# Self-attention of a fused transformer block: values copied straight into both halves, another order of products, alternating halves

## The chip, the core and the metric

The kernel runs on one core of a Trainium2 chip, as one launch. The metric is the time on the device in microseconds; of several runs the median counts. The core has TensorE (PE; its weight loads are listed apart as PEld), VectorE (DVE), ScalarE (ACT), GpSimd (POOL) and SyncE (SP), which issues most of the DMAs. Each engine works through its own queue in order; semaphores make one wait for another.

## The reference, cut to what matters

x has 16 sequences of 64 tokens with 256 features, 1024 tokens in all. Four steps each add to x: a cross-attention to a context, a ternary feed-forward, a second cross-attention, and the block below, gated. The change concerns its first half.

```python
xn = _rmsnorm(x, w_ln1)
q = (xn @ Wq.T).reshape(b, s, 16, 16); k = ...; v = ...
attn = jnp.einsum('bqhd,bkhd->bhqk', q, k) / 4
attn = softmax(where(causal, attn, -inf))
h = jnp.einsum('bhqk,bkhd->bqhd', attn, v).reshape(b, s, hid)
x = residual + h @ Wo.T
xn = _rmsnorm(x, w_ln2)
# router: 2 of 8 experts for each token, then the experts' SiLU networks
```

## The kernel before, in words

All is written out engine by engine in `build`: the order in which a line stands in an engine's function is the order of its queue. Tokens are cut into 8 tiles of 128 (two sequences each), numbered t.

**Values.** TensorE makes the values in four banks of PSUM (R[0] to R[3]), two tiles in each (lines 732 to 740). ScalarE copies each bank to `v_sb` (1126). The context products of a sequence want its values twice: `vexp[0:64]` holds the first head of each pair, `vexp[64:128]` the second, whichever partition half the sequence's tokens stood in. So TensorE multiplies `v_sb` by a permutation that swaps the halves (746), and ScalarE (1132, 1133, 1136) and VectorE (1441) fill `vexp` from `v_sb` and from the swapped banks. TensorE waits for all of this (748, 749) before its loop.

**Loop over tiles on TensorE** (809 to 841). Iteration t transposes the probabilities of tile t into R[0] and R[1] (817); ScalarE copies these out (1153, 1154); 32 passes of 16 products make the context in R[2] with a column of row sums (832). The scores of tile t+2 follow: four products of an identity with the causal mask open the four banks of Y (718), 16 products of 32 rows and 64 columns add the scores (725). VectorE takes row maxima and subtracts (1419, 1424), ScalarE takes the exponential (1121). VectorE divides the context by its sums (1500, 1503). TensorE transposes the context (`self_out`, 758), ScalarE copies it (1157), TensorE multiplies by Wo (`self_proj`, 766), VectorE adds it to the residual x1 (`self_add`, 1448). x1 is transposed (775), copied (`x_out`, 1145) and multiplied by the router's weights (`route`, 782).

**Routing.** VectorE copies the logits (1452), picks two experts (`top_two`), TensorE counts the tokens ahead (`ranks`), VectorE turns that to slots (`slots`), for groups of 3, 2, 1, 1 and 1 tiles. GpSimd then scatters each tile's rows twice by these slots (`scatter`, 1749): 16 indirect DMAs, in order. When all have landed SP loads the experts' rows (314), and 23 blocks of the expert loop follow (871, 891).

`swap` is the permutation, `ident` and `ident_b` are identities, `causal` is the mask, which repeats after 64 rows.

Of the kernel before, what the change touches and what calls it, by code (L numbers as in the profile page):

```python
# [29 lines left out]
P = 128  # L30
# [24 lines left out]
def build(nc, a):  # L55
    with ExitStack() as ctx:
# [129 lines left out]
        v_sb = reg_c[:, 3072:5120].rearrange("p (t n) -> p t n", t=NT)  # L186
# [16 lines left out]
        logit_at = [R[0][:, 0:NE]] * (NT - 2) + [Y[2][:, 0:NE], Y[3][:, 0:NE]]  # L203
# [4 lines left out]
        hT_at = [R[3][:, 0:DM]] * (NT - 1) + [Y[3][:, 0:DM]]  # L208
        x1T_at = [R[3][:, DM:2 * DM]] * (NT - 1) + [Y[1][:, 0:DM]]

        def f(ap):
# [22 lines left out]
            "aw_high", "aw_low", "qk2_mm", "q2", "k2", "v2_mm", "v2", "vs_a", "vs_v",  # L234
# [189 lines left out]
        def _(pe):  # L424
# [284 lines left out]
            def self_scores(t):  # L709
# [7 lines left out]
                for r in range(4):  # L717
                    pe.matmul(Y[r][:, 0:DM], ident_b[:, :], causal[:, :].unsqueeze(1).broadcast_to([P, 4, SQ]),
                              start=True, stop=False, skip_group_check=True)
# [24 lines left out]
            for g in range(4):  # L744
                pe.wait_ge(S["v2"], g + 1)
                pe.matmul(R[g][:, :], swap[:, :], v_sb[:, 2 * g:2 * g + 2, :].rearrange("p t n -> p (t n)"),
                          start=True, stop=True).then_inc(S["v2_mm"], 1)
# [3 lines left out]
            def self_out(t):  # L751

                pe.wait_ge(S["h2"], t + 1)
                if 1 <= t < NT - 1:

                    pe.wait_ge(S["x2"], t)
# [52 lines left out]
            for t in range(NT):  # L809
# [12 lines left out]
                if t >= 2:  # L822
                    x1_transposes(t - 2)
                if t >= 1:
                    self_out(t - 1)
# [3 lines left out]
                for b in range(2):  # L829
                    for g in range(8):  # L830
# [5 lines left out]
                if t >= 2:  # L836
                    route(t - 2)
                if t + 2 < NT:
                    self_scores(t + 2)
                if t >= 1:  # L840
                    self_proj(t - 1)

            self_out(NT - 1)
            x1_transposes(NT - 2)
            self_proj(NT - 1)
            route(NT - 2)
            ranks(2)
# [68 lines left out]
        def _(act):  # L916
# [206 lines left out]

            for g in range(4):
                act.wait_ge(S["v2_mm"], g + 1)
                copy(v_sb[:, 2 * g:2 * g + 2, :].rearrange("p t n -> p (t n)"), R[g][:, :]).then_inc(S["v2"], 1)
                if g == 1:
                    self_exp(0)
            act.wait_ge(S["zeroed"], 1)
            act.wait_ge(S["v2"], 4)  # L1130
            v_all = v_sb[:, :, :].rearrange("p t (g r d) -> p t g r d", g=8, r=2)
            copy(vexp[0:64, 0:NB:2, :, 0:AD], v_all[0:64, :, :, 0, :])
            copy(vexp[64:128, 1:NB:2, :, AD:2 * AD], v_all[64:128, :, :, 1, :])
            for g in range(4):
                act.wait_ge(S["v2_mm"], 4 + g + 1)
                copy(vexp[0:64, 4 * g + 1:4 * g + 4:2, :, 0:AD], v_parts(R[g])[0:64, :, :, 0, :]).then_inc(S["vs_a"], 1)
# [13 lines left out]
            for t in range(NT + 1):  # L1150
                if t < NT:
                    act.wait_ge(S["pt2_mm"], t + 1)
                    copy(pt2[t % 2][:, 0:512], R[0][:, :])
                    copy(pt2[t % 2][:, 512:1024], R[1][:, :]).then_inc(S["pt2"], 1)
# [3 lines left out]
                if t >= 2:  # L1158
                    x_out(t - 2)
                if t + 1 < NT:  # L1160
                    self_exp(t + 1)
# [39 lines left out]
        def _(dve):  # L1201
# [225 lines left out]
            dve.wait_ge(ld["small"], SMALL)  # L1427
            link(dve.tensor_reduce(in_pair[:, :], head_mask[:, :].rearrange("p (g j) -> p j g", j=2), AX.X, ALU.add))
# [10 lines left out]
            for g in range(4):  # L1439
                dve.wait_ge(S["v2_mm"], 4 + g + 1)  # L1440
                dve.tensor_copy(vexp[64:128, 4 * g:4 * g + 3:2, :, AD:2 * AD],
# [51 lines left out]
            for t in range(NT):  # L1493
                if t + 1 < NT:
                    self_softmax(t + 1)
                if t == 7:
                    slots(1)
                dve.wait_ge(S["av2_mm"], t + 1)
# [352 lines left out]
```

## Time and profile before

| | |
|---|---|
| runs, median (lowest to highest) | 670.0 us (668.82 to 672.41) |
| the profiled execution's own time | 665.28 us |
| its span | 663.5 us |
| granted TensorE clock, mean | 0.972 |
| busy in the span: PE, DVE, ACT, POOL | 88%, 54%, 49%, 39% |
| HBM traffic | 56.72 MB read, 16.74 MB written |

Times in the profile count from the span's start. A share of busy time is a mean over stages with different limits, so the stage of the change (some 439 to 507 us) has to be read by itself. A PEld row is a weight load, which can run ahead of the product; a product in a 4-byte type shows as two passes (x32 for 16). In a timeline's row stand start, length, engine, line, operation and tiles; a bracket gives idle time before it and what ended it.

### The profile page before, as it was taken

To read this page: it belongs to the slowest core of one execution; us is meant where nothing else is said; L and a number is where in the kernel's file an instruction comes from. 1 tells how busy PE (TensorE), PEld (TensorE's weight loads), DVE (VectorE), ACT (ScalarE), POOL (GpSimd) and SP (SyncE) were. 2 spreads that over 40 slices of the span, in tenths; PEclk is the share of its full clock that TensorE was granted. 3 is DMA by queue.
4 is the path that set the end of the run, shared out by engine and by line. 5 is a ranking of instruction groups with operands and counts; after the bars stand their busy time and mean duration, and the time that the engine had idled before them with its cause. 6 is when DMAs were issued, how large, how long until landed. Compare 5 with 4: busy or idle time off the path is not lost.

```text
span 663.5 us, 12918 instructions
## 1 busy us (share of the span) xinstructions
PE 585.1 (88%) x5046; PEld 482.6 (73%) x5046; DVE 359.8 (54%) x759; ACT 324.4 (49%) x686; POOL 261.1 (39%) x362
## 2 busy tenths in 40 slices
PE   1798999999999988798999996888983999999990
PEld 0687999999998876687888885767771566666660
DVE  5457767767767668454555455555663333222224
ACT  2588877878877346454444432254441322333310
POOL 3354555555544222125222224800066344444430
PEclk9999999999999989999999999799995999999995
DMA  8999100000300004000000000011045489988925
GB/s 325 351 309 315 66 2 1 1 2 1 144 1 1 2 1 159 1 2 1 1 0 0 0 1 1 1 58 40 2 136 215 150 307 325 321 318 314 313 84 198
DMA packets 30053, 74.20 MB, mean 112 GB/s; under 512 B 3408, under 2 KB 20176, under 8 KB 26288
## 3 DMA queue, kind: packets, MB, share of 16 engines
q1 hardware_dynamic: 26800, 67.29, 29.9%
q0 software_dynamic: 1872, 5.13, 2.0%
q10 hardware_dynamic: 1328, 1.05, 0.5%
q8 instruction: 36, 0.59, 0.4%
q14 instruction: 17, 0.14, 0.1%
HBM read 56.72 MB, written 16.74 MB: 111 GB/s over the span
## 4 chain that ended last, share of the span: by engine, by line
PE 70%; DVE 13%; POOL 6%; ACT 5%; issue 3%; DMA 3%; SPq 0%; POOLq 0%; DVEq 0%; ACTq 0%
PE banks L871 12%; PE bank L427 6%; PE bank L891 5%; PE bank L461 5%; PE bank L429 5%; PE bank L428 5%; PE banks L427 5%; PE banks L428 4%; PE banks L429 4%; POOL rnorm L1661 3%; PE bank L497 3%; PE bank L659 2%; PE bank L832 2%; DVE norm_buf L1314 2%; DVE sumsq L1310 2%
## 5 line engine op out<-in xcount | busy, mean ns | idle before, releaser
L1637 POOL TENSOR_TENSOR probs<-probs,srec 128x512 f32<-128x512 f32 x32 | 33.4, 1043 | 102.2 <-DVE srec L1403 72.4
L1314 DVE TENSOR_TENSOR norm_buf<-norm_buf,rnorm 128x512 f32<-128x512 f32 x64 | 42.7, 688 | 48.7 <-POOL rnorm L1661 48.7
L1283 DVE TENSOR_TENSOR act_r<-bank,act_r 128x512 fp32r<-128x512 f32 x64 | 41.0, 683 | 43.5 <-ACT act_r L919 43.4
L427 PE MATMUL banks<-w_r,act_r 128*128 128x256 f32 x192 | 58.5, 305 | 3.8 <-POOL w_r L1643 3.4
L1661 POOL TENSOR_TENSOR rnorm<-sumsq_eps,neg_half 128x4 f32<-128x4 f32 (+1 forms) x48 | 58.8, 1224 | 3.8
L1176 ACT ACTIVATE ctxT<-banks,row_rstd 128x512 f32<-128x512 f32 x23 | 15.8, 687 | 83.4 <-PE banks L871 83.4
L919 ACT ACTIVATE qT<-bank 128x512 f32<-128x512 f32 (+1 forms) x41 | 23.1, 563 | 65.1 <-PE bank L429 64.6
L428 PE MATMUL banks<-w_r,act_r 128*128 128x256 f32 x192 | 54.1, 282 | 0.0
L429 PE MATMUL banks<-w_r,act_r 128*128 128x256 f32 x192 | 54.0, 281 | 0.0
L919 ACT ACTIVATE norm_buf<-bank 128x512 f32<-128x512 f32 x64 | 38.4, 599 | 28.3 <-PE bank L429 28.3
L1778 POOL DMA_INDIRECT results<-kT,send_to x23 | 25.4, 1104 | 67.0 <-issue 46.7
L1310 DVE TENSOR_REDUCE sumsq<-reg_e 128x4 f32<-128x512 f32 x64 | 42.8, 670 | 11.4 <-ACT reg_e L994 11.4
L871 PE MATMUL banks<-reg_c,reg_e 128*128 128x512 f32 x96 | 46.8, 613 | 0.6 <-DVE reg_e L1571 0.6
L1657 POOL TENSOR_TENSOR sumsq_eps<-sumsq,eps 128x4 f32<-128x4 f32 (+1 forms) x48 | 18.7, 390 | 63.3 <-DVE sumsq L1310 63.3
L497 PE MATMUL bank<-ident,norm_buf 128*128 128x128 f32 x256 | 39.2, 281 | 3.7 <-DVE norm_buf L1314 2.6
L427 PEld LDWEIGHTS banks<-w_r,act_r 128*128 128x128 f32 x192 | 36.4, 190 | 6.6 <-issue 4.1
L1580 DVE SCALAR_TENSOR_TENSOR ctx_tok<-banks,row_rstd,ctxT 128x512 f32<-128x512 f32 x23 | 17.3, 751 | 42.4 <-PE banks L871 42.4
L919 ACT ACTIVATE kT<-bank 128x256 f32<-128x256 f32 (+1 forms) x87 | 38.7, 444 | 3.1 <-PE bank L881 3.1
L919 ACT ACTIVATE act_r<-bank 128x512 fp32r<-128x512 f32 x64 | 34.7, 598 | 11.1 <-PE bank L461 11.1
L461 PE MATMUL bank<-probsT,ctx_tok 64*128 64x128 f32 x512 | 37.2, 285 | 1.9 <-ACT probsT L919 1.7
L461 PEld LDWEIGHTS bank<-probsT,ctx_tok 64*128 64x128 f32 x512 | 31.2, 187 | 9.6 <-issue 7.9
L994 ACT ACTIVATE reg_e<-bank 128x512 f32<-128x512 f32 x64 | 38.1, 595 | 0.0
(291 smaller groups left out, 1669.1 us busy)
## 6 DMA issues: line engine op xcount, KB each, us to landing
reg_c<-in_gu SPq DMA_DIRECT2D x12, 1024.0 KB, 5.4
rows<-reg_e SPq DMA_DIRECT2D x1, 10320.0 KB, 40.2
reg_c<-in_dn SPq DMA_DIRECT2D x12, 512.0 KB, 6.6
reg_d<-in_gu SPq DMA_DIRECT2D x6, 1024.0 KB, 5.7
reg_e<-in_gu SPq DMA_DIRECT2D x5, 1024.0 KB, 5.8
reg_c<-in_wo SPq DMA_DIRECT2D x2, 2048.0 KB, 12.1
reg_d<-in_dn SPq DMA_DIRECT2D x6, 512.0 KB, 7.0
reg_d<-rows SPq DMA_DIRECT2D x23, 129.0 KB, 2.8
```

The source lines that it names most:

```text
L427: pe.matmul(out, lh, rh, start=start, stop=False, skip_group_check=True)
L428: pe.matmul(out, lh, rl, start=False, stop=False, skip_group_check=True)
L429: return pe.matmul(out, ll, rh, start=False, stop=stop, skip_group_check=True)
L461: ins = pe.matmul(banks[b][:, P * j:P * (j + 1)], ctx_tok[r, 4 * n.half() + j, :], pT[r, j, :], start=True, stop=True)
L497: ins = pe.transpose(bank[:, P * g:P * (g + 1)], raw[:, j, g, :], ident[:, :])
L871: ins = pe.matmul(bank[:, :], xgT[i % 4][:, P * k:P * (k + 1)], w[:, :, m, k, :], start=k == 0, stop=k == KC - 1)
L919: return act.activation(out, in_, ACT.Copy)
L994: act.activation(squares[:, j % 2, :, :].rearrange("p g d -> p (g d)"), bank[:, :], ACT.Square, scale=float(HD) ** -0.5).then_inc(L0["squa ...
L1283: dve.tensor_tensor(ac_l[:, :, t:t + 4, half].rearrange("p h t q -> p t h q"), bank[:, :].rearrange("p (t h q) -> p t h q", t=4, h=2), f(a ...
L1310: dve.tensor_reduce(sumsq[:, j, :], squares[:, j % 2, :, :], AX.X, ALU.add).then_inc(L0["sumsq"], 1)
L1314: dve.tensor_tensor(raw[:, j, :, :], raw[:, j, :, :], rnorm[:, j, :].unsqueeze(2).broadcast_to([P, 4, HD]), ALU.mult).then_inc(L0["scaled" ...
L1661: pool.tensor_tensor(rnorm[:, j:j + n, :].rearrange("p j g -> p (j g)"), sumsq_eps[:, j:j + n, :].rearrange("p j g -> p (j g)"), neg_half[ ...
```

## The change

- The values go from the banks straight into `vexp`, from either partition half into either half: ScalarE and VectorE take two copies of each bank. The swap products, `v_sb` and its copies are gone.
- TensorE's loop: `self_proj(t - 1)` stands right behind the transposes; `x1_transposes(t - 1)` and `self_out(t)` stand at the end of iteration t. ScalarE's copies of the transposed context and of x1 stand ahead of the big copies; on VectorE the residual sum stands ahead of the context's division. The tail is reordered to match.
- The context products take the two sequences of a tile in turn, product by product, and so alternate the output's partition halves.
- The four mask products use 64 rows each, the upper and the lower half in turn. For that VectorE copies two blocks within `ident_b`.

```diff
@@ self_scores, on TensorE
                 for r in range(4):
-                    pe.matmul(Y[r][:, 0:DM], ident_b[:, :], causal[:, :].unsqueeze(1).broadcast_to([P, 4, SQ]),
+                    d = slice(64 * (r % 2), 64 * (r % 2 + 1))
+                    pe.matmul(Y[r][:, 0:DM], ident_b[d, :], causal[d, :].unsqueeze(1).broadcast_to([64, 4, SQ]),
                               start=True, stop=False, skip_group_check=True)
...
-            for g in range(4):
-                pe.wait_ge(S["v2"], g + 1)
-                pe.matmul(R[g][:, :], swap[:, :], v_sb[:, 2 * g:2 * g + 2, :].rearrange("p t n -> p (t n)"),
-                          start=True, stop=True).then_inc(S["v2_mm"], 1)
@@ loop over tiles, on TensorE
                 if t == 7:
                     ranks(1)
-                if t >= 2:
-                    x1_transposes(t - 2)
+                    route(5)
                 if t >= 1:
-                    self_out(t - 1)
+                    self_proj(t - 1)
                 if t == 5:
                     ranks(0)
                 pe.wait_ge(S["pt2"], t + 1)
-                for b in range(2):
-                    for g in range(8):
+                for g in range(8):
+                    for b in range(2):
...
-                if t >= 2:
+                if 2 <= t < 7:
                     route(t - 2)
                 if t + 2 < NT:
                     self_scores(t + 2)
+                if t == 7:
+                    ranks(2)
                 if t >= 1:
-                    self_proj(t - 1)
-
-            self_out(NT - 1)
-            x1_transposes(NT - 2)
+                    x1_transposes(t - 1)
+                self_out(t)
+
             self_proj(NT - 1)
             route(NT - 2)
-            ranks(2)
             x1_transposes(NT - 1)
@@ values, on ScalarE
+            act.wait_ge(S["zeroed"], 1)
             for g in range(4):
                 act.wait_ge(S["v2_mm"], g + 1)
-                copy(v_sb[:, 2 * g:2 * g + 2, :].rearrange("p t n -> p (t n)"), R[g][:, :]).then_inc(S["v2"], 1)
+                copy(vexp[0:64, 4 * g:4 * g + 4:2, :, 0:AD], v_parts(R[g])[0:64, :, :, 0, :])
+                copy(vexp[64:128, 4 * g:4 * g + 4:2, :, AD:2 * AD], v_parts(R[g])[0:64, :, :, 1, :]).then_inc(S["vs_a"], 1)
                 if g == 1:
                     self_exp(0)
-            act.wait_ge(S["zeroed"], 1)
-            act.wait_ge(S["v2"], 4)
...
@@ values and identity, on VectorE
             dve.wait_ge(ld["small"], SMALL)
+            dve.tensor_copy(ident_b[0:64, 64:128], ident_b[0:64, 0:64])
+            dve.tensor_copy(ident_b[64:128, 0:64], ident_b[64:128, 64:128])
...
-                dve.wait_ge(S["v2_mm"], 4 + g + 1)
-                dve.tensor_copy(vexp[64:128, 4 * g:4 * g + 3:2, :, AD:2 * AD],
+                dve.wait_ge(S["v2_mm"], g + 1)
+                dve.tensor_copy(vexp[0:64, 4 * g + 1:4 * g + 4:2, :, 0:AD], v_parts(R[g])[64:128, :, :, 0, :])
+                dve.tensor_copy(vexp[64:128, 4 * g + 1:4 * g + 4:2, :, AD:2 * AD],
                                 v_parts(R[g])[64:128, :, :, 1, :]).then_inc(S["vs_v"], 1)
@@ loop over tiles, on VectorE
                 if t + 1 < NT:
                     self_softmax(t + 1)
+                if t >= 1:
+                    self_add(t - 1)
                 if t == 7:
                     slots(1)
+                    take_logits(5)
+                    top_two(2)
                 dve.wait_ge(S["av2_mm"], t + 1)
...
-                if t >= 2:
+                if 2 <= t < 7:
                     take_logits(t - 2)
...
-                if t >= 1:
-                    self_add(t - 1)
```

Some banks of the last tiles move too (`logit_at`, `hT_at`), so that nothing is overwritten.

TensorE's queue in one iteration of the loop, before; it begins with the transposes of the probabilities (`reg_b`), then come x1's (`reg_a`), the context's (`norm_buf`), the context products (`reg_d`), the router (`wr_raw`), masks, scores, and the output product (`ctxT`):

```order
L817 MATMUL bank<-ident,reg_b 128x128 x8
L775 MATMUL bank<-ident,reg_a 128x128 x2
L758 MATMUL bank<-ident,norm_buf 128x128 x2
L832 MATMUL bank<-reg_d,probs 64x34 x16
L782 MATMUL bank<-wr_raw,qT 128x8 x2
L718 MATMUL banks<-causal,ident_b 128x256 x4
L725 MATMUL banks<-reg_e,qT 64x128 x16
L766 MATMUL bank<-reg_a,ctxT 128x256 x2
```

The same in the changed kernel, whose line numbers differ by a few:

```order
L813 MATMUL bank<-ident,reg_b 128x128 x8
L762 MATMUL bank<-reg_a,ctxT 128x256 x2
L827 MATMUL bank<-reg_d,probs 64x34 x16
L778 MATMUL bank<-wr_raw,qT 128x8 x2
L718 MATMUL banks<-causal,ident_b 128x256 x4
L725 MATMUL banks<-reg_e,qT 64x128 x16
L771 MATMUL bank<-ident,reg_a 128x128 x2
L754 MATMUL bank<-ident,norm_buf 128x128 x2
```

The output product has moved up behind the transposes, and the two pairs of transposes from there to the end.

VectorE's queue in iteration 4, before, ahead of the choice of experts that ends it: maximum, subtraction, reciprocal, division (`norm_buf`), logits and residual sum (`reg_a`):

```order
L1419 TENSOR_REDUCE row_max<-banks 128x16
L1424 TENSOR_TENSOR reg_b<-banks,row_max 128x1024
L1500 RECIPROCAL row_rec<-bank 128x16
L1503 TENSOR_TENSOR norm_buf<-bank,row_rec 128x256
L1452 COPY logits<-bank 128x8
L1448 TENSOR_TENSOR reg_a<-bank,reg_a 128x256
```

And in the changed kernel:

```order
L1408 TENSOR_REDUCE row_max<-banks 128x16
L1413 TENSOR_TENSOR reg_b<-banks,row_max 128x1024
L1440 TENSOR_TENSOR reg_a<-bank,reg_a 128x256
L1496 RECIPROCAL row_rec<-bank 128x16
L1501 TENSOR_TENSOR norm_buf<-bank,row_rec 128x256
L1444 COPY logits<-bank 128x8
```

The residual sum has moved from behind the logits to ahead of the reciprocal.

## Rows read from the trace of the kernel before

**Rows 1.** Chain of waits that ended last: start us, us, what.

```profile
503.37 3.49 DMA rows<-reg_a,slot
```

**Rows 2.** Stretch of one iteration: length, busy PE, PEld, DVE, ACT, POOL; granted clock; DMA.

```profile
464.43:471.00 6.57, 5.83 (x88) 5.00 (x88) 3.53 (x7) 3.09 (x8) 0.00 (x0) 1.00 0.01 2
```

**Rows 3.** Timeline, from the keys to the first transposes of the loop.

```profile
430.67 2.58 DVE L1433 TENSOR_TENSOR reg_e<-bank,in_pair 128x1024 f32<-128x1024 f32 x2 [2.67 <-PE bank L429]
...
439.05 0.60 ACT L919 ACTIVATE reg_c<-bank 128x512 f32<-128x512 f32 x1 [0.84 <-PE bank L429]
...
440.02 0.30 PEld L746 LDWEIGHTS bank<-reg_c,swap 128*128 128x128 f32 x2 [0.17 <-issue]
...
443.76 0.43 DVE L1441 COPY reg_d<-bank 64x256 f32<-64x256 f32 x1 [0.43 <-PE bank L746]
...
444.26 0.86 PEld L817 LDWEIGHTS bank<-ident,reg_b 128*128 128x128 f32 x8 [1.36 <-ACT reg_d L919]
```

**Rows 4.** Timeline, from the context products of tile 3 to those of tile 4.

```profile
464.43 1.73 PEld L832 LDWEIGHTS bank<-reg_d,probsT 128*64 128x64 f32 x32 [0.98 <-ACT probsT L919]
...
466.21 0.52 PEld L782 LDWEIGHTS bank<-wr_raw,qT 128*128 128x128 f32 x4
...
466.57 0.42 PEld L718 LDWEIGHTS banks<-causal,ident_b 128*128 128x128 bf16 x4
466.61 0.42 DVE L1503 TENSOR_TENSOR norm_buf<-bank,row_rec 128x256 f32<-128x256 f32 x1
466.68 0.60 PE L718 MATMUL banks<-causal,ident_b 128*128 128x256 bf16 x4
...
467.20 0.45 PEld L725 LDWEIGHTS banks<-reg_e,qT 32*64 32x64 f32 x32 [0.21 <-issue]
...
467.82 0.73 PEld L766 LDWEIGHTS bank<-reg_a,ctxT 128*128 128x128 f32 x4 [0.17 <-issue]
...
468.58 1.01 PEld L817 LDWEIGHTS bank<-ident,reg_b 128*128 128x128 f32 x8
...
469.33 1.21 DVE L1419 TENSOR_REDUCE row_max<-banks 128x16 f32<-128x1024 f32 x1
469.56 0.25 PEld L775 LDWEIGHTS bank<-ident,reg_a 128*128 128x128 f32 x2
...
469.78 0.25 PEld L758 LDWEIGHTS bank<-ident,norm_buf 128*128 128x128 f32 x2
...
470.58 1.22 DVE L1424 TENSOR_TENSOR reg_b<-banks,row_max 128x1024 f32<-128x1024 f32 x1
...
471.00 1.74 PEld L832 LDWEIGHTS bank<-reg_d,probs 128*64 128x64 f32 x32 [0.97 <-ACT probs L919]
```

**Rows 5.** Timeline of weight loads, scores of the second cross-attention and the next product.

```profile
325.77 1.01 PEld L659 LDWEIGHTS bank<-ctxT,qT 128*64 128x64 f32 x32
326.85 0.19 PEld L427 LDWEIGHTS bank<-xT_h,w_r 128*128 128x128 f32 x1
```

**Rows 6.** Waits by line, 431 to 510 us: total, times, longest.

```profile
PEld banks L725 <- issue: 1.7, 8, 0.2
```

**Rows 7.** Timeline of the last iterations and the scatters.

```profile
475.15 1.01 PEld L817 LDWEIGHTS bank<-ident,reg_b 128*128 128x128 f32 x8
...
483.48 1.25 POOL L1749 DMA_INDIRECT rows<-reg_a,slot  x1 [51.56 <-DVE slot L1491]
...
487.37 1.01 PEld L817 LDWEIGHTS bank<-ident,reg_b 128*128 128x128 f32 x8
...
492.29 0.42 DVE L1503 TENSOR_TENSOR norm_buf<-bank,row_rec 128x256 f32<-128x256 f32 x1
...
493.84 0.16 DVE L1461 MAX8 top<-logits 128x8 f32<-128x8 f32 x1
...
494.78 0.17 DVE L1475 TENSOR_REDUCE mine_sum<-mine 128x8 bf16<-128x16 bf16 x1
...
499.59 0.95 POOL L1749 DMA_INDIRECT rows<-reg_a,slot  x1 [0.72 <-DVE slot L1491]
```

## What I expect of it

> **What bounds the kernel now.** I read the chain of waits in order of time first, then the busy time by stretches, then the timeline around the self-attention. The chain runs through TensorE from the start of that stage to its end; after that through the 16 scatters of rows, the last of which starts at 503.37 us and takes until the rows can be read back [rows 1]. The expert loop hangs on these rows and is not touched. So the stage is worth what it brings the last scatter forward.
>
> Within one iteration TensorE is busy for 5.83 of 6.57 us, VectorE for 3.53, ScalarE for 3.09, and the granted clock is 1.00, 2.4 GHz [rows 2]. The timeline of that iteration, read by its weight loads (PEld), gives what the 6.57 us consist of [rows 4]: context products 1.78 (464.43 to 466.21), router product 0.36, masks 0.63, scores 0.62, output product 0.76, and 2.42 from the start of the transposes (468.58) to the next context products (471.00). The sum is 6.57. In the 2.42 TensorE works for 0.98 on the transposes and twice 0.22 on x1's and the context's own; the rest is the wait for ScalarE's two copies out of PSUM.
>
> **The values, copied straight.** Before, the values are done when ScalarE starts its last copy of them at 439.05; TensorE then starts the swaps at 440.02, and the transposes of iteration 0 at 444.26, when the last copies (443.76 + 0.43) have ended [rows 3]. The four swaps go. Instead ScalarE and VectorE take two copies each of a bank as soon as it is done. A copy of that shape is 0.43 on VectorE; after the last bank two make 0.86, so 439.91, which is before TensorE ends the scores of iteration 1 (at 440.02 it was free for the swap). The transposes start at about 440.02: **4.24 us** earlier. A copy that changes the partition half is in no row. If it cost nothing more, the 4.24 stand; if twice as much, 0.75 are lost. I take the same price, because the nearest row has the same shape and source. The two copies of 64x64 within the identity stand on VectorE ahead of the keys' masks. There VectorE waits for TensorE, 2.67 us at 430.67 [rows 3], which hides them; without that cover they would cost under 0.86, two copies of the larger shape.
>
> **Context products on alternating halves.** 32 passes take 1.78 us now; first the 16 that write one partition half, then those for the other. The scores of the second cross-attention are the nearest row: also 32 passes with weights of 128x64, but they change the half with each product, and they take 1.08 (325.77 to 326.85) although each streams 64 columns and not 34 [rows 5]. I take 1.08, so 0.70 less per iteration. The bounds are 1.78 (no gain) and the pace of the score products, 0.62 for 32 passes [rows 4], which would save 1.16.
>
> This is where a rule speaks against the change: the Trainium skill, "TensorE: Matmul & The Clock Gate", under Part 3's "The mechanism", says that a weight load overlaps a running matmul only where the row group differs. Here both halves use all 128 rows. By that rule the order of halves brings nothing and the sum ends at rival A's time; the trace disagrees with it, with 34 ns per pass in the row just named against 56 in the context products.
>
> **Masks on alternating halves.** The scores' first pass comes 0.52 after the masks' first (466.68 to 467.20) [rows 4]. The four weight loads, which keep step with the passes, are listed with 0.42 from the first one's start to the last one's end, so the change of tile shape costs an estimated 0.10. With two 64-row halves at a time the masks take half of 0.42, and one more change of shape stands ahead of them: 0.63 - 0.21 + 0.10 = 0.52. Bounds: 0.42 (no further change of shape seen), and 0.84 (no overlap and 0.21 more, the idle time that the weight loads show at each of 8 such changes [rows 6]).
>
> The Trainium skill, "TensorEngine Tiling (Array Packing)", "Key Properties", says that a change of the tiling mode drains TensorE. The trace agrees in that the 0.21 comes at each change; taken at that price the masks would stay at 0.63 and the sum would be some 0.7 us poorer.
>
> **The new order.** The output product of the tile before goes behind the transposes, into the wait for the copies: 0.98 + 0.76 = 1.74 is still under 2.42, so its 0.76 are free. Its cover is that wait; without it the 0.76 return. Its own inputs, the context's transposed copy and x1's, are ScalarE copies that now stand ahead of the two big copies in the queue; they run while TensorE transposes (0.98), so I price them at nothing. x1's transposes and the context's own come out of the wait, to the end of the iteration: +0.44. The context's own now stands ahead of the next iteration's transposes and waits for VectorE's normalized context, which was ready at 467.03, 0.82 after the last weight load of the context products [rows 4], call it 0.87 with the signal. Behind those products TensorE has 0.36 + 0.52 + 0.62 + 0.22 = 1.72 of other work, so it doesn't wait, if VectorE is free: its softmax of the next tile (469.33 to 471.80, 2.47) and the residual sum now stand ahead. The scores end about 0.3 before the transposes start, so VectorE is done with both about 2.7 after that start; the context products end at 2.42 + 1.08 = 3.50.
>
> So an iteration becomes 2.42 + 1.08 + 0.36 + 0.52 + 0.62 + 0.44 = **5.44**, from iteration 2 to 5. Iteration 0 has no router product and one pair of transposes: 4.86. Iteration 1: 5.08. Iteration 6 has no scores, so it does wait for the context: 2.42 + 1.08 + 0.87 + 0.22 = 4.59. Sum to the transposes of iteration 7: 4.86 + 5.08 + 4 x 5.44 + 4.59 = 36.29, against 487.37 - 444.26 = 43.11 now [rows 3, 7]: **6.82 us** less.
>
> **The tail.** From the transposes of iteration 7 to the 13th scatter it is 12.22 now (487.37 to 499.59), 6.88 of that after the normalized context is ready (492.71) [rows 7]. In the new order VectorE has the residual sum of tile 6 (whose product ends about 2.9 after the transposes' start), slots, a copy and a choice of experts ahead of tile 7's context. The choice takes 1.11 (493.84 to 494.95) for six small operations, so about 0.19 each; four more are 0.75; with the sum's 0.42 and the context's own 0.7 the context is ready at 5.9, not 5.34. **0.6 us** are lost; bounds 0 and 1.5, as all of this work is in front or behind it.
>
> **Sum.** 4.24 + 6.82 - 0.6 = 10.5 us. The profiled execution took 665.28 us, so it would be 654.8. The median of the runs shown is 670.0, 4.7 above the profiled one, and against that I forecast **659.5 us**.
>
> **Rivals.**
> A. The halves don't overlap in the context products (other operands, 34 columns). Seven times 0.70 come back: 664.4. Against it stands the row of the scores; for it, that no row shows this shape alternating. Chance 0.08.
> B. The scatters' queue becomes the bound: 16 of them take 503.37 - 483.48 = 19.89 from first to last [rows 1, 7]. Now the first follows the transposes of iteration 5 (475.15) by 8.33. In the new order the slots no longer wait for a residual sum: the context of tile 5 is ready at 3.50 + 0.87 = 4.37, four small operations of 0.19 make 5.1, and with GpSimd's start I expect some 5.5. Those transposes start at 440.02 + 4.86 + 5.08 + 3 x 5.44 = 466.28; with 5.5 the last scatter could be issued at 491.7, before the 492.9 of my sum, so it doesn't bind. If it stays 8.33, it is 494.5, 8.9 earlier than now: 661.1. Chance 0.12.
> C. Slower. VectorE has not got softmax and sum (2.47 + 0.42) behind it when the context products end, so TensorE, whose queue now holds the next transposes behind the context's, waits for them in each iteration: 2.42 + 1.08 + 0.87 + 2.89 + 0.22 = 7.48. Seven make 52.4, 9.25 more than now; less 4.24, plus 0.6, it is 675.6. It decides once VectorE's softmax starts about 0.8 later than I work out. VectorE's 3.53 of work per iteration speak against it. Chance 0.03.
> D. A milder C: VectorE comes late by 2 us and not 2.89, so 1.2 of it are waited for in each of seven iterations, 8.4 in all: 667.9. The same speaks for and against it. Chance 0.07.
>
> **How the numbers follow.** The forecast has the remaining 0.70. A measurement of this kernel can tell about 0.5%, 3.35 us, from no change. The forecast, A and B are faster than that: 0.90; D is within it: 0.07; C is slower: 0.03. The low end is the forecast less seven times 0.33 (context products most of the way from 1.08 to the scores' pace), less 0.5 for the masks: 656.7, rounded to 656.0 for the median's own spread. The high end takes in A: 664.5.
>
> **What would show it.** Right: no swap; transposes of iteration 0 at about 440; 32 context passes in 1.1; iterations of 5.4; the normalized context ready before TensorE has issued the scores; last scatter near 493. Wrong: the context passes still at 56 ns each; a wait of TensorE for the normalized context in each iteration; a last scatter that follows the one before without a gap from the first on (B).

## The result, and the profile after

The changed kernel takes **654.54 us** (median of 4 runs, 654.14 to 654.86) against 670.81 us (668.82 to 672.41) of the kernel before, whose fourth run moved its median from 670.0: a ratio of 0.9766, 95% interval 0.9732 to 0.98. It is faster, as forecast, but 5.0 us below the forecast and 1.5 us below the range's low end.

The profiled execution of the changed kernel took 654.86 us. Against the 665.28 us of the one that the sum was made from, that is 10.4 us, and the sum said 10.5. The median fell by 16.3 us. So what the prediction got wrong is mainly how the one profiled execution stands to the usual ones. That the sum comes so close is partly luck, as the account below shows: errors of 1 us in its parts cancel.

The page of the changed kernel, busy time by engine:

```profile
span 653.1 us, 12908 instructions
PE 577.1 (88%) x5038; PEld 474.9 (73%) x5038; DVE 362.3 (55%) x765; ACT 321.9 (49%) x684; POOL 261.1 (40%) x362
```

The values, in the changed kernel's timeline (all engines, start and length in us), as answer to [rows 3]:

```profile
440.30 0.78 ACT L914 ACTIVATE reg_d<-bank 64x256 f32<-64x256 f32 x2 [0.35 <-PE bank L428]
440.30 0.43 DVE L1432 COPY reg_d<-bank 64x256 f32<-64x256 f32 x1 [0.57 <-PE bank L428]
...
440.74 0.43 DVE L1433 COPY reg_d<-bank 64x256 f32<-64x256 f32 x1
...
441.24 0.85 PEld L813 LDWEIGHTS bank<-ident,reg_b 128*128 128x128 f32 x8 [0.27 <-ACT reg_d L914]
```

No swap stands there any more. L1432 copies from the lower partition half into the upper one, L1433 stays in its half: both take 0.43. The transposes wait 0.27 for ScalarE's copies. From the last bank's copies to the transposes of iteration 0 it is 0.94 us (440.30 to 441.24), where it was 5.21 (439.05 to 444.26 [rows 3]). The stage itself began 1.25 us later than in the profile before.

One iteration by its weight loads, as answer to [rows 4]:

```profile
460.89 0.91 PEld L813 LDWEIGHTS bank<-ident,reg_b 128*128 128x128 f32 x8
461.97 0.73 PEld L762 LDWEIGHTS bank<-reg_a,ctxT 128*128 128x128 f32 x4 [0.17 <-issue]
463.21 1.01 PEld L827 LDWEIGHTS bank<-reg_d,probs 128*64 128x64 f32 x32 [0.51 <-ACT probs L914]
464.27 0.52 PEld L778 LDWEIGHTS bank<-wr_raw,qT 128*128 128x128 f32 x4
464.81 0.11 PEld L718 LDWEIGHTS banks<-causal,ident_b 64*128 64x128 bf16 x4
465.13 0.45 PEld L725 LDWEIGHTS banks<-reg_e,qT 32*64 32x64 f32 x32 [0.21 <-issue]
465.76 0.20 PEld L771 LDWEIGHTS bank<-ident,reg_a 128*128 128x128 f32 x2 [0.17 <-issue]
465.93 0.25 PEld L754 LDWEIGHTS bank<-ident,norm_buf 128*128 128x128 f32 x2
466.14 0.91 PEld L813 LDWEIGHTS bank<-ident,reg_b 128*128 128x128 f32 x8
```

From transposes to transposes it is 5.25 us, where it was 6.57. The output product (L762) runs in the wait for ScalarE's big copies, of which 0.51 is left. The context products take 1.06 (463.21 to 464.27), and the context's transposes (L754) wait for nothing.

Scatters on GpSimd, the three that waited for their slots and the last one, as answer to [rows 1, 7]:

```profile
471.47 1.25 POOL L1742 DMA_INDIRECT rows<-reg_a,slot  x1 [39.11 <-DVE slot L1483]
...
479.89 0.96 POOL L1742 DMA_INDIRECT rows<-reg_a,slot  x1 [0.85 <-DVE slot L1483]
...
489.32 0.95 POOL L1742 DMA_INDIRECT rows<-reg_a,slot  x1 [2.17 <-DVE slot L1483]
...
493.11 0.96 POOL L1742 DMA_INDIRECT rows<-reg_a,slot  x1 [0.30 <-issue]
```

GpSimd still waits for slots ahead of the 13th, by 2.17 us, so the queue doesn't bind. The last scatter starts at 493.11, forecast 492.9. The tail, from the transposes of iteration 7 (475.82) to the 13th scatter, took 13.50 us, where it was 12.22.

### The profile page after: what moved, and what is told of

It is laid out like the page before. It is cut to its first block, busy times and chain, and to the rows that moved or that the text cites. A ratio compares the mean times of both kernels' runs of the same rounds, so it can differ in the third digit from the quotient of the medians.

```text
span 653.1 us, 12908 instructions
## 1 busy us (share of the span) xinstructions
PE 577.1 (88%) x5038; PEld 474.9 (73%) x5038; DVE 362.3 (55%) x765; ACT 321.9 (49%) x684; POOL 261.1 (40%) x362
## 4 chain that ended last, share of the span: by engine, by line
PE 69%; DVE 13%; POOL 7%; ACT 5%; DMA 3%; issue 3%; SPq 0%; POOLq 0%; DVEq 0%; ACTq 0%
PE banks L866 12%; PE bank L426 6%; PE bank L886 5%; PE bank L460 5%; PE bank L427 5%; PE bank L428 5%; PE banks L426 5%; PE banks L427 4%; PE banks L428 4%; PE bank L496 3%; POOL rnorm L1654 3%; PE bank L658 2%; DVE norm_buf L1303 2%; DVE sumsq L1299 2%; PE bank L448 1%
## 5 line engine op out<-in xcount | busy, mean ns | idle before, releaser
L915 ACT ACTIVATE qT<-bank,gqk 128x256 f32<-128x256 f32 x64 | 30.8, 481 | 14.8 <-PE bank L496 13.8
```

## The experiments

**Theory 1**: the usual execution of the kernel before loses time because TensorE's granted clock falls to half, 1.2 GHz, in the loop, behind waits that the change removes. **Theory 2**, as experiments 10 to 12 test it: the excess of a usual execution is spread over many stretches, ahead of the loop and behind it too. The expectations of experiments 1 and 2 still have two theories in its place, 2 (longer over the whole program or ahead of this stage) and 3 (plain scatter). All ratios are to runs of the kernel before beside it.

**1. The kernel before, again.** No edit.

> The kernel before, unchanged, profiled once more. Theory 1: its profiled execution of 665.28 us was quicker than its runs (668.82 to 672.41) because TensorE's granted clock fell in the runs, and not in that profile, in a stretch that the change removes (the waits around the value swaps and in the loop, 439 to 500 us); then a new profile shows 668 to 672 us, a mean clock below 0.972, and a stretch at half clock there. Theory 2: the runs of before are longer over the whole program, or ahead of the self-attention; then the self-attention lasts 64 us again (439 to 503) and the added 4 to 6 us lie elsewhere. Theory 3: the profiled one was only the quickest of a scatter; a new one then falls anywhere from 665 to 672.

Measured: 671.24 us (668.19 to 673.02), ratio 1.0001 (0.998 to 1.0023). Its profile has a span of 671.3 us, 7.8 more than the first one: 2.8 at the loop's first transposes (447.10 for 444.26), 3.0 in the loop, 2.0 behind the last scatter. In the loop the clock was 0.83 over 440 to 460 us, where it had been 1.00. The 3.0 speak for theory 1, the 2.8 and 2.0 against it alone.

**2. The values alone.**

```diff
-                copy(v_sb[:, 2 * g:2 * g + 2, :].rearrange("p t n -> p (t n)"), R[g][:, :]).then_inc(S["v2"], 1)
+                copy(vexp[0:64, 4 * g:4 * g + 4:2, :, 0:AD], v_parts(R[g])[0:64, :, :, 0, :])
+                copy(vexp[64:128, 4 * g:4 * g + 4:2, :, AD:2 * AD], v_parts(R[g])[0:64, :, :, 1, :]).then_inc(S["vs_a"], 1)
...
-                pe.matmul(R[g][:, :], swap[:, :], v_sb[:, 2 * g:2 * g + 2, :].rearrange("p t n -> p (t n)"),
-                          start=True, stop=True).then_inc(S["v2_mm"], 1)
```

> The kernel before with the straight copies of the values alone. By the trace the first transposes start 4.2 us earlier and nothing behind them changes: 665.3 - 4.2 = 661.1 in an execution like the profiled one, 666 against runs of 670. Theory 1: if the clock falls because of the swaps' waits, the scatter goes with them and the runs come to 661 to 662. Theories 2 and 3: 666, with the scatter of before.

Measured: 664.09 us (662.67 to 664.86), ratio 0.9911 (0.9883 to 0.994), so 6.2 us for a term of 4.24. In its profile the loop starts at 441.55 and takes 59.14 us to the last scatter, its iterations at full clock. The median lies between the 661 to 662 of theory 1 and the 666 of the others, so it decides nothing; the term is read from the stretch, in experiment 6 as well.

**3. The change without alternating context products.**

```diff
-                for g in range(8):
-                    for b in range(2):
+                for b in range(2):
+                    for g in range(8):
```

> The changed kernel with the context products in the old order, first one half and then the other. The trace of the changed kernel has 1.01 to 1.06 us for the 32 passes, that of before 1.78, so 0.72 x 7 iterations come back: 659.6. A rival, that the wait for the normalized context or the scatters' queue already covers part of it, gives 657 to 658.

Measured: 661.19 us (660.52 to 662.24), 6.6 over the changed kernel. One iteration by its weight loads:

```profile
461.39 1.73 PEld L827 LDWEIGHTS bank<-reg_d,probsT 128*64 128x64 f32 x32 [0.51 <-ACT probsT L914]
463.17 0.52 PEld L778 LDWEIGHTS bank<-wr_raw,qT 128*128 128x128 f32 x4
```

The 32 passes take 1.78 us again, and an iteration 5.97 instead of 5.25: 0.72, the forecast term was 0.70. Rival A falls. The 6.6 us are not all of this: seven iterations bring 5.03 us, of which 3.45 reach the last scatter, because this execution's tail ran at full clock; the rest lies ahead of the loop (1.3) and behind the last scatter (2.0).

**4. The change with the masks over all 128 rows**, and without the two copies within the identity.

```diff
-                    d = slice(64 * (r % 2), 64 * (r % 2 + 1))
-                    pe.matmul(Y[r][:, 0:DM], ident_b[d, :], causal[d, :].unsqueeze(1).broadcast_to([64, 4, SQ]),
+                    pe.matmul(Y[r][:, 0:DM], ident_b[:, :], causal[:, :].unsqueeze(1).broadcast_to([P, 4, SQ]),
```

> The changed kernel with masks of 128 rows and without the two copies within the identity. Masks take 0.32 us per iteration in the changed kernel and 0.63 before, so 0.31 x 6 come back: 656.4. A rival, that they are covered, gives 654.5.

Measured: 656.92 us (655.65 to 657.49), 2.4 over the changed kernel. One iteration:

```profile
459.97 0.52 PEld L777 LDWEIGHTS bank<-wr_raw,qT 128*128 128x128 f32 x4
460.33 0.43 PEld L717 LDWEIGHTS banks<-causal,ident_b 128*128 128x128 bf16 x4
460.97 0.45 PEld L724 LDWEIGHTS banks<-reg_e,qT 32*64 32x64 f32 x32 [0.21 <-issue]
```

Router and masks take 0.36 + 0.64 here, 0.54 + 0.32 in the changed kernel: 0.14 an iteration, some 1.0 us over the loop. The rest of the 2.4 isn't the masks. In this profile the loop was even shorter (51.23 us to the last scatter, against 51.87, its tail nearly all at full clock), and the time lies behind the last scatter. The output product of tile 7, first in this kernel and then in the changed one, shows that clock:

```profile
483.77 1.13 PE L761 MATMUL bank<-reg_a,ctxT 128*128 128x256 f32 x4 [0.47 <-ACT ctxT L913]
482.43 2.08 PE L762 MATMUL bank<-reg_a,ctxT 128*128 128x256 f32 x4 [0.47 <-ACT ctxT L914]
```

**5. The new order alone**, in the kernel before: `self_proj(t - 1)` behind the transposes, `x1_transposes(t - 1)` and `self_out(t)` at the iteration's end, VectorE and ScalarE as in the change.

> The kernel before with the new order of the loop alone (output product behind the transposes, the two pairs of transposes ahead of them). By the sum: 0.76 us of output product hidden per iteration against 0.44 us for the pairs that come out of their cover, 0.32 x 7 = 2.2 us, less 0.6 to 1.3 us in the tail: 668.6 to 669.5 us, about 1 us under the before of the same call. Rival, the order hides the output product but VectorE's add and softmax then come late for the next scores (0.42 us an iteration): no gain or 1 us slower, 670 to 673 us.

Measured: 666.97 us (664.43 to 668.45), ratio 0.9942 (0.992 to 0.9963). Two transposes of its timeline:

```profile
468.90 0.90 PEld L817 LDWEIGHTS bank<-ident,reg_b 128*128 128x128 f32 x8
...
475.00 0.90 PEld L817 LDWEIGHTS bank<-ident,reg_b 128*128 128x128 f32 x8
```

6.10 us an iteration instead of 6.57: 0.47 for a term of 0.32. The wait for the copies begins 0.1 us earlier, and the pairs of transposes cost 0.38, not 0.44. The rival (no gain, 670 to 673 us) is refuted; the median is 1.6 us better than the low end of the expected 668.6 to 669.5.

**6. The change without the values** (swap and copies as before).

> The changed kernel with the values copied as before (through SBUF and the swap product); new order, masks and alternating context products stay. By the in-stage sum, the values are worth 4.3 us: 658.8 us. By theory 1 the swap's waits can bring the half clock back in the first iterations (3.0 us in the repeated run of before): 660 to 662 us.

Measured: 660.31 us (657.88, 658.94, 661.67, 662.57). The profiled one is that of 661.67:

```profile
447.94 1.52 PEld L832 LDWEIGHTS bank<-reg_d,probs 128*64 128x64 f32 x32 [1.41 <-ACT probs L919]
449.53 0.13 PEld L719 LDWEIGHTS banks<-causal,ident_b 64*128 64x128 bf16 x4
450.07 0.75 PEld L726 LDWEIGHTS banks<-reg_e,qT 32*64 32x64 f32 x32 [0.41 <-issue]
...
451.42 1.72 PEld L818 LDWEIGHTS bank<-ident,reg_b 128*128 128x128 f32 x8
```

Behind 1.41 us of waiting the clock falls within the first context products: scores 0.75 instead of 0.45, transposes 1.72 instead of 0.91. The loop starts 4.43 us later than in the changed kernel (445.67 to 441.24, with 0.89 and 0.90 as granted clock over 420 to 440 us): the values' term was 4.24. The wait alone does not bring the clock down: the changed kernel waits 1.42 us at the same place (443.51 us) and keeps 1.00 there. What this kernel has besides is the swaps and a wait ahead of the first transposes.

**7. The same with TensorE's waits filled** by products whose result nobody reads, ahead of the first transposes and in the first two iterations.

```diff
+            filler(R[0], 6)
             pe.wait_ge(S["vs_a"], 4)
...
+                if t <= 1:
+                    filler(R[2], 11 if t == 0 else 4)
                 pe.wait_ge(S["pt2"], t + 1)
```

> The changed kernel with the values copied as before, as in the run that took 657.9 to 662.6 us, with 6 products whose result nobody reads ahead of the first transposes, 11 ahead of the first context products and 4 in the next iteration. Theory 1: the runs near 662 us were those whose clock fell in the first iterations (2.7 us in the profiled one), so these go, and all runs lie at 657.5 to 660 us, 4.3 us behind the changed kernel. Rival: two groups 3 to 4 us apart as before.

Measured: 659.09 us (657.64 to 660.57). The two runs near 662 have no counterpart, and the profiled loop runs at 1.00. Theory 1 holds for these iterations, with few runs behind it.

**8 and 9. The kernel before with TensorE's waits filled**, in the first three iterations (3, 6, 3 and 3 products), then in all (6 ahead, 11, then 8 each).

> The kernel before with idle stretches of TensorE filled by products whose result nobody reads: 3 (of 128x256, about 0.15 us each) ahead of the first transposes, where it waited for the values (1.36 us), 6 ahead of the first context products (1.41 us of waiting), 3 in each of the next two iterations. No work is taken away. Theory 1, that the usual run of the kernel before loses time to a granted clock that falls behind these waits (0.68 over 450 to 460 us in the repeated run, 1.00 in the run profiled first): a median of 664 to 667.5 us, and 1.00 in that window. Rival, the loss arises upstream of the loop or by chance whatever TensorE does here: 669 to 672 us, and half clock in the same windows as often as before.

Measured: 668.95 us (665.6 to 671.08), ratio 0.9967 (0.9946 to 0.9988). The first iterations stayed at 1.00, but the clock fell from 469 to 472 us.

> The kernel before with idle TensorE filled in every iteration of the self-attention loop: 6 products whose result nobody reads ahead of the first transposes, 11 between the first transposes and the first context products, 8 in each later iteration (about 0.11 us each, in waits of 1.4 and some 1.0 us). With fewer of them, in the first three iterations alone, the first iterations kept the full clock, but a stretch at half clock came at 468 to 472 us, and the median fell by 1.6 us only. Theory 1 (waits of TensorE inside the loop are what the clock falls behind): no half clock between 445 us and the last scatter, loop of 59.1 to 59.6 us from the first transposes to the last scatter, median 666 to 668 us. Rival (the fall comes whatever TensorE does there): a stretch of 3 us is still there in half of the runs or more, 669 to 671 us.

Measured: 669.71 us (668.28 to 671.97), ratio 0.9991 (0.9969 to 1.0013). TensorE in stretches (busy time, instructions, granted clock, DMA share, GB/s):

```profile
440.00:460.00 20.00, 19.92 (x261) 1.00 0.22 79
460.00:480.00 20.00, 20.00 (x298) 1.00 0.01 2
480.00:500.00 20.00, 18.47 (x222) 1.00 0.34 103
```

The half clock is out of the loop, yet the median stays. In the time, theory 1's number fell, its rival's held, though not the rival's stretch at half clock. Part of that is the useless products' own cost: iterations take 6.64 instead of 6.57 us and the tail 13.03 instead of 12.22, so the loop lasts 60.20 us to the last scatter and not the expected 59.1 to 59.6. The rest shows that the loop is not the only place.

**10 to 13. The kernel before profiled three more times, the changed one once more.** No edit.

> The kernel before, unchanged, profiled again. Stretches of the first profiled execution: 444.3 us to the first transposes, 59.1 to the last scatter, 5.5 to the transposes of the rows, 137.8 to the last product's end, 16.8 to the end. Theory 1, the excess lies in the loop at half clock: 62 in the second stretch, the others within 0.5. Theory 2, it is spread over all stretches by where the clock falls: 445.7 or 447.1 in the first, 59 to 62 in the second, 5.5 to 7 in the third, about 139 in the fourth.

> As the last one: theory 1, 62 us in the second stretch and the others as profiled first; theory 2, 1 to 3 us in each of several stretches.

> As the last one: theory 1, 62 us in the second stretch and the others as profiled first; theory 2, 1 to 3 us in each of several stretches.

> The changed kernel, unchanged, profiled again. Its first profile: 441.2 us to the first transposes, 51.9 to the last scatter, 4.9 to the transposes of the rows. If the changed kernel's short spread (654.1 to 654.9 us) comes from a clock that falls at the same places each time: 441.2, 51.9 and 4.9 within 0.3 again, and half clock from 482 to some 502 us again. If the places move from run to run as in the kernel before: one of the stretches 1 us off or more.

Measured: 670.62, 670.99, 670.72 us; the changed kernel 658.5, beside 672.16 of the kernel before. TensorE in stretches, of the profile that the prediction was made from:

```profile
420.00:440.00 20.00, 20.00 (x174) 0.96 0.01 2
440.00:460.00 20.00, 16.57 (x222) 1.00 0.21 79
460.00:465.00 5.00, 4.26 (x65) 1.00 0.02 3
465.00:480.00 15.00, 13.76 (x213) 1.00 0.01 2
```

of the first of the three new ones:

```profile
420.00:440.00 20.00, 20.00 (x136) 0.90 0.00 1
440.00:460.00 20.00, 16.57 (x230) 1.00 0.23 80
460.00:465.00 5.00, 5.00 (x68) 0.67 0.02 3
465.00:480.00 15.00, 13.44 (x190) 1.00 0.00 1
```

and of the changed kernel's first:

```profile
420.00:440.00 20.00, 20.00 (x139) 0.90 0.01 2
440.00:460.00 20.00, 18.24 (x349) 1.00 0.22 80
460.00:465.00 5.00, 4.89 (x88) 1.00 0.01 3
465.00:480.00 15.00, 14.58 (x241) 1.00 0.16 55
480.00:500.00 20.00, 7.32 (x44) 0.55 0.77 250
```

Ahead of the loop the new profile was at 0.90 and not 0.96, and from 460 to 465 us at 0.67. All five stretches, in us, from the same events in every trace (first transposes of the loop, start of the last scatter, first transposes of the rows, end of the last product, end):

| | to the loop | to the last scatter | to the rows | to the last product | to the end | span |
|---|---|---|---|---|---|---|
| before, of the prediction | 444.26 | 59.11 | 5.52 | 137.80 | 16.81 | 663.5 |
| before, mean of the three | 445.57 | 60.70 | 6.28 | 138.87 | 17.62 | 669.0 |
| changed, first profile | 441.24 | 51.87 | 4.91 | 137.65 | 17.43 | 653.1 |
| changed, experiment 13 | 442.51 | 51.88 | 5.78 | 139.05 | 17.48 | 656.7 |

Theory 2 holds: the usual execution of the kernel before is 5.5 us longer, by 1.3, 1.6, 0.8, 1.1 and 0.8. The loop's 1.6 is one stretch at half clock; the three new profiles agree on it within 0.01. For the changed kernel the places move too: in experiment 13 the first stretch is 1.27 and the fourth 1.40 us longer than in its first profile, the loop the same.

The fourth stretch follows the clock behind the gathered rows. TensorE in stretches: the prediction's profile, the first of the three, the changed kernel's first:

```profile
510.00:515.00 5.00, 4.81 (x9) 0.63 0.03 12
515.00:520.00 5.00, 5.00 (x9) 0.53 0.00 0
500.00:505.00 5.00, 5.00 (x11) 0.75 0.00 0
```

Each is the stretch in which half clock ends. From the first transposes of the rows to that end it is 4.8 us in the first, 7.5, 6.6 and 6.9 in the three, 4.5 in the changed kernel's first and 7.3 in experiment 13. The fourth stretch is 137.8, 139.1, 138.7, 138.8, 137.7 and 139.1 us long: about half a microsecond for each microsecond at half clock. So its 1.1 is this.

The third stretch follows the landing of the last scatter. By the chain of waits it takes 3.49 us in the prediction's profile [rows 1], 3.72, 4.60 and 4.27 in the three, and in the changed kernel's first:

```profile
493.11 2.79 DMA rows<-reg_a,slot
```

Behind it follow some 2 us for the rows' own transfer in every one.

**14 to 16. The expert stage's start at full clock.** The changed kernel with products whose result nobody reads, first 56 behind the last rank product, then 73 and 5 more behind the first transposes of the rows, then 17 more in the tail.

```diff
             ins.then_inc(S["route_mm"], 1)
+            filler(73)
...
             row_transposes(0)
+            filler(5)
```

> The changed kernel with 56 products of 128x256 whose result nobody reads behind the last rank product, in the stretch of 9.1 us in which TensorE waits for the gathered rows. In the changed kernel the expert stage then starts at half clock for 4.5 us (498.0 to 502.5 us). Theory 1's mechanism (idle TensorE, then half clock, then time lost where TensorE bounds): the stage starts at full clock, 1.5 to 2.2 us gained, 652.3 to 653.2 us. Rival a, the start of the expert stage waits for weights or VectorE anyway: no change, 654.5 us. Rival b, the fillers run at half clock throughout (56 x 0.21 = 11.8 us against 9.1 us): up to 2.7 us slower, 657 us.

Measured: 655.43 us (654.88 to 657.6), ratio 0.9768 (0.9752 to 0.9785): no gain. The clock had risen at 492 us, but TensorE idled for 2.0 and 0.6 us behind the last of the 56, and from 499 us it was at 0.50 again.

> The changed kernel with 73 instead of 56 products whose result nobody reads while TensorE waits for the gathered rows, and 5 more behind the first transposes of the rows (wait of 0.61 us). With 56 the clock was up from 492 us on, but fell again at 499 us behind idle stretches of 2.0 and 0.6 us. Theory 1: with these filled the expert stage starts at full clock, 1.5 to 2.2 us gained: 652.4 to 653.2 us. Rival a, the clock falls all the same, or the expert stage waits for something else: 654.5 to 655.5 us.

Measured: 653.29 us (653.04 to 653.39), ratio 0.9757 (0.9724 to 0.979). The first expert products of this kernel:

```profile
498.53 0.38 PE L865 MATMUL bank<-ident,reg_d 128*128 128x128 f32 x2
498.75 0.71 PE L746 MATMUL banks<-causal,ident_b 128*128 128x256 bf16 x5
499.52 1.96 PE L871 MATMUL banks<-reg_c,reg_e 128*128 128x512 f32 x4
```

and of the changed kernel:

```profile
498.02 0.69 PE L860 MATMUL bank<-ident,reg_d 128*128 128x128 f32 x2 [9.11 <-DMA reg_d<-rows]
499.32 3.54 PE L866 MATMUL banks<-reg_c,reg_e 128*128 128x512 f32 x4 [0.61 <-DVE reg_e L1564]
```

The same four passes take 1.96 instead of 3.54.

> As the last one, with 8 + 2 + 4 + 3 more of these products in the waits of the loop's tail (1.00, 0.27, 0.47 us and ahead of the last transposes), where the changed kernel ran at half clock from 482 us on. Theory 1: the tail comes out 0.7 to 1.3 us shorter besides: 651.3 to 652.3 us. Rival, the clock falls there all the same because the tail holds too little work, or fillers delay the rank products: 0 to 1 us slower than the last one.

Measured: 654.1 us (652.27 to 656.13), ratio 0.9781 (0.9744 to 0.9818). The tail at full clock brought the last scatter 1.6 us forward (50.27 from the first transposes), but from there to the rows it took 7.05 us instead of 4.91. Loop and gathering together are 57.3 us, against 56.8.

**17 and 18. The changed kernel and the one with 73 + 5 products, five rounds side by side.**

> The changed kernel, unchanged, in five rounds. If its first four runs (654.1 to 654.9 us) were the usual ones: a median of 654 to 655.5 us and a ratio of 0.976 to 0.98. If they were quick ones: 655.5 to 658.5 us, a spread of 3 to 4 us, and a ratio of 0.978 to 0.983.

Measured: 654.36 us (653.27 to 654.53), ratio 0.9754 (0.9731 to 0.9777); stretches 440.37, 51.88, 4.90, 137.75, 17.40. So the first four runs were usual ones, and the single 658.5 was not; it ran on another chip than these five, and whether that matters isn't shown.

> The changed kernel with 73 + 5 products whose result nobody reads ahead of the expert stage, as in the run of 653.3 us. Its stretch from the first transposes of the rows to the last product was 135.8 us against 137.7 and 139.1 us in the two profiles of the changed kernel: 1.9 to 3.3 us under the changed kernel in this call. Rival, the gain is lost in a longer gathering of rows: within 1 us.

Measured: 653.1 us (651.77 to 654.35), ratio 0.9735 (0.9712 to 0.9759). The gain lies between the two expectations (1.9 to 3.3 us, or within 1). From the rows to the last product it is 135.76, 1.9 to 2.0 less than in the changed kernel's first and last profiles. Of that, 1.3 us arrive in the median, and the two intervals overlap: the stretch is shown, the gain of the whole is likely, not certain.

## Why the prediction was wrong in size, its mechanisms mostly right

**The step that failed** is the last one of the sum: "The median of the runs shown is 670.0, 4.7 above the profiled one, and against that I forecast 659.5". It took the profiled execution's distance to the median for something that both kernels share. Experiments 10 to 12 show what that distance consists of, and the table shows that the changed kernel's usual execution keeps only the part ahead of the loop and at the end. Against the usual one before, it gains 4.33 in the first stretch, 8.83 in the second, 1.37, 1.22 and 0.19 in the others, 15.9 us in all. The sum had 4.24, 6.22 and nothing. Against experiment 13, the one long execution of the changed kernel, the gain is 12.3 us: the loop's 8.8 stand in both comparisons, the rest moves with the places of half clock and the scatters' landing.

What the sum forecast for an execution like the profiled one, and what the changed kernel's first profile has in its place: 1.2 us more ahead of the loop and 0.6 more at the end, 1.0 less in the loop, 0.6 and 0.2 less in the two stretches behind it. The errors cancel to 0.1, so that 10.4 meets 10.5 is luck in part; for the 4.7 on top nothing was left, as the 1.2 and 0.6 are what this execution has of it, and they are in the 10.4 already.

- The half clock in the loop's iterations, 1.6 of the 8.83, is in four of five profiles of the kernel before and in no profile of a kernel that has the whole new loop and the straight values. That TensorE's waits bring it is supported by experiments 6, 7 and 9; but the profiled loops of experiments 2 and 5, with the old waits in whole or in part, didn't have it either, so where it falls may depend on when the loop starts, too. Its cause stays open.
- The 1.22 is the longer half clock at the start of the expert stage (7.0 us in the mean of the three, 4.5 in the changed kernel's first profile). The 1.37 is the later landing of the last scatter (4.20 and 2.79 us); why it lands later is not shown. Neither is certain to be the change's own: in experiment 13 the changed kernel lost 0.87 and 1.40 of them again.

**The terms.** Values: 4.27 us measured from the last bank's copies, 4.43 in experiment 6, forecast 4.24. A copy into the other partition half costs no more, as assumed.

Loop: 34.58 us from the first transposes to those of iteration 7 (441.24 to 475.82), forecast 36.29, so 1.7 better. An iteration has 5.25 and not 5.44 us:

- Context products 1.06, forecast 1.08. The rule that speaks against the change (the Trainium skill, "TensorE: Matmul & The Clock Gate", Part 3, "The mechanism") is not what these rows show: with all 128 rows in use for both halves, a pass takes 33 ns alternating and 56 ns in blocks (experiment 3).
- Masks 0.32, forecast 0.52, but the router's slot ahead of them grew from 0.36 to 0.54: together 0.14 gained, forecast 0.11. So something costs 0.18 ahead of the masks and not within them, where the further change of shape is. That fits the drain at a change of the tiling mode that the Trainium skill names ("TensorEngine Tiling (Array Packing)", "Key Properties"), and no run sets it apart from another cause. In iterations 0 and 1, where no router stands ahead of the masks, 0.22 are gained (4.44 us against 4.66 in experiment 4, and 4.71 against 4.93).
- Transposes to context products 2.32, forecast 2.42; the two pairs of transposes 0.38, forecast 0.44.

Tail: 1.28 us lost to the 13th scatter, forecast 0.6. The price was right in sign for another reason. The normalized context came 5.6 us after the transposes, forecast 5.9; but from 482 us on the clock was at half, and the output product of tile 7 took 2.08 us, where that of tile 6 took 1.11. The same tail at full clock (experiments 4 and 7) takes 11.90 us, 0.3 less than the old one's 12.22: the half clock costs 1.6, and the work put ahead of the context is more than made up. The loop and its tail are then 50.3 us and not 51.9 (experiments 7 and 16).

**The rivals.** B: the first scatter came 5.33 us after the transposes of iteration 5, forecast 5.5, and the queue waits for slots. C and D: TensorE waited for the normalized context in iterations 0 and 6 and in the tail alone, by its weight loads 0.17, 0.24 and 0.51 us. The low end of the range (656.0) covered better products and masks, but no error of the 4.7.

## What to carry to other kernels

One profiled execution is a sample: before a sum is set against a median, cut two or three profiles of the same kernel at the same events, and see in which stretches the profiled one was short. Differences of 1 to 3 us between variants, as in experiments 2 and 4, are read from the stretch that the edit touches, not from the medians. And the stage behind TensorE's longest wait started at half clock here: useless products in the wait shortened it where they lasted up to the first real one, and not where they ended 2 us before it.

## What was not expected of the hardware

- The loop starts between 444.3 and 447.1 us in the profiles of the kernel before, and between 439.9 and 442.6 us in those of the changed kernel with and without useless products, by where the clock stood at half ahead of it (granted clock over 420 to 440 us: 0.96 in the earliest of either kind, 0.86 in the latest).
- In the tail a full clock brought nothing to the rows (experiment 16): the scatters came 1.6 us earlier and the rows 2.1 us later behind them, because the last scatter took 4.88 us to land instead of 2.79. Experiment 7 has the same: 50.33 and 6.33 us, 56.7 together against 56.8. The DMA engines were 0.93 busy over 480 to 490 us in the changed kernel and in experiment 16, so the transfers may be what decides there; that was not tried.
- 56 useless products that ended 2 us too early gave nothing back; 73 and 5 more did.
